# Two transformer layers in one program on eight cores: another order at block openings, in both row tails and in the time mixing, eight row buffers, and a first block whose R inputs are made by ScalarE and GpSimd

**Profile.** The page is one execution under the profiler, slowest core; times in us unless marked ns, Lnnn a source line. Parts: engine busy times, 40 slices in busy tenths (PEclk is TensorE's granted clock), DMA queues, the critical chain, the costliest instruction groups (busy, mean ns, idle before and its releaser), DMA issues.

```text
span 1471.9 us, 20790 instructions; the slowest of 8 cores (1454.4 to 1471.9 us)
## 1 busy us (share of the span) xinstructions
PE 1257.5 (85%) x6010; PEld 511.7 (35%) x6129; DVE 646.9 (44%) x1478; ACT 733.5 (50%) x1249; POOL 255.7 (17%) x276
## 2 busy tenths in 40 slices
...
GB/s 147 84 15 16 15 15 1 64 52 1 47 82 134 76 155 82 171 145 118 112 0 147 147 66 185 15 73 72 29 72 129 124 156 66 58 152 77 1 87 28
DMA packets 48257, 118.35 MB, mean 80 GB/s; under 512 B 20624, under 2 KB 25104, under 8 KB 42774
## 3 DMA queue, kind: packets, MB, share of 16 engines
...
## 4 chain that ended last, share of the span: by engine, by line
PE 67%; DVE 12%; issue 9%; ACT 5%; DMA 4%; POOL 1%; SPq 1%; DVEq 0%; ACTq 0%; POOLq 0%; another core or an unknown queue 0%
PE SL L1163 11%; PE SL L1175 8%; PE CX L430 8%; PE P L390 6%; PE SL L1477 5%; PE SL L406 5%; PE P L1175 4%; PE CX L1175 4%; PE P L503 4%; PE P L383 3%; DVE XL L1551 2%; DVE CXS L930 2%; PE CX L1163 2%; PE P L1163 2%; PE SL L503 2%
## 5 line engine op out<-in xcount | busy, mean ns | idle before, releaser
L1163 PE MATMUL SL<-XT,W 128*128 128x512 bf16 x746 | 170.1, 381 | 8.8 <-ACT XT L566 5.0
L633 ACT ACTIVATE PB<-SL 128x1024 bf16<-128x1024 f32 x140 | 138.9, 1016 | 48.3 <-PE SL L406 45.9
L630 ACT ACTIVATE PB<-SL,BSP 128x512 bf16<-128x512 f32 (+1 forms) x240 | 133.3, 619 | 43.4 <-PE SL L406 42.0
L390 PE MATMUL P<-XB,WQK 128*128 128x512 bf16 x496 | 137.9, 386 | 17.3 <-DMA XB<-xT 16.5
L406 PE MATMUL SL<-QK 64*128 64x512 bf16 (+3 forms) x640 | 117.4, 363 | 14.6 <-ACT PB L633 7.8
L1175 PE MATMUL SL<-W,H 128*128 128x512 bf16 x502 | 119.3, 392 | 0.7 <-issue 0.2
L1234 ACT ACTIVATE H<-SL,CP 128x512 bf16<-128x512 f32 x96 | 65.6, 688 | 94.7 <-PE SL L1163 93.6
L1163 PEld LDWEIGHTS SL<-XT,W 128*128 128x128 bf16 x768 | 74.4, 98 | 95.0 <-issue 9.5
L430 PE MATMUL CX<-PB,VTHI 128*128 128x512 bf16 (+3 forms) x313 | 89.8, 369 | 18.8 <-DVE CXS L930 12.2
L1321 DVE SCALAR_TENSOR_TENSOR XE<-SL,STATS,XE 128x512 f32<-128x512 f32 x16 | 11.7, 749 | 195.9 <-PE SL L1175 133.2
L923 DVE CAST QK<-P 128x512 bf16<-128x512 f32 x64 | 44.2, 690 | 113.3 <-PE P L390 110.7
...
## 6 DMA issues: line engine op xcount, KB each, us to landing
...
```

Of the source, the lines that this page charges most:

```text
L390: mm = e.matmul(out, k.WQK[:, w0:w0 + 128], k.XB[c][:, b * 512:b * 512 + 512], start=(c == 0), stop=(c == NC - 1))
L630: ac = e.activation(pb[:, i * 512 + lo:(i + 1) * 512], sl[:, i * 512 + lo:(i + 1) * 512], AF.Exp, scale=0.125, bias=k.BSP[:, b:b + 1])
L633: ac = e.activation(pb, sl, AF.Exp, scale=0.125)
L1163: mm = e.matmul(P[up_bank(l, i)], w[:, q + c * 128:q + c * 128 + 128], k.XTS[l][b][:, c * 512:c * 512 + 512], start=(c == 0), stop=(c == N ...
```

**Old kernel.**

| what | us |
|---|---|
| three runs | 1470.09, 1492.33, 1570.58 (median 1492.33) |
| the profiled execution, its own time | 1473.78 |
| span of its slowest core, first to last instruction | 1471.9 |
| spans of the eight cores | 1454.4 to 1471.9 |
| PE busy in that span | 1257.5 (85%) |
| ACT, DVE, POOL busy | 733.5, 646.9, 255.7 |

**Task.**

```
x = layernorm(x + attention(x))        # 16 heads of 64, causal, a linear distance bias, softmax, Wo
x = layernorm(x + routed_ffn(x))       # the 1024 tokens with the highest score x.w_router go through
                                       # gelu(x W1 + b1) W2 + b2, times sigmoid(score), and are added
xx = x shifted by one token
k, v, r = (x*m + xx*(1-m)) @ W.T       # m = time_mix_k, time_mix_v, time_mix_r; one W each
y = wkv(k, v)                          # recurrence over time: decayed sums of e^k v and e^k, their ratio
x = layernorm(x + (sigmoid(r) * y) @ Wo.T)
x = layernorm(where(score(x) > 1024th score, gelu(x W1 + b1) W2 + b2, x))
```

**Modification.**

1. At a block opening PE does the projections and the Wo half of the step first and then the context.
2. There are eight row buffers for layer 0, in space that the QK weights and the last part of x leave; tiles 0 to 7 are loaded at once, 8 to 15 as `LOAD_AT` says.
3. In the tail of layer 0 `turn` comes between the Wo halves 25 and 28; the two last `spread_out` of either layer move behind the second and the sixth gelu of the FFN.
4. In the tail of layer 1 the slots come before all Wo halves; the attributes of tiles 0 to 11 are made when tile 11 is scored; POOL scales the gathered rows before it loads two weight groups.
5. The second halves of RTA and KTA are loaded in the FFN, behind scatters 3 and 5.
6. In the first mixing block PE writes each difference a second time, to bank 6; ACT multiplies it by the R factor into a buffer E and POOL adds the shifted copy. DVE keeps K and V. All other R inputs stay on DVE.
7. `LERPS` makes the inputs one unit earlier from unit 3 on; the difference alternates between two banks up to input 13.
8. `SPREAD_LAG`, `COPY_LAG`, `COMPARE_LAG` and `COUNT_LAG` go up by one half unit; tiles 8 to 11 come at half units 51, 53, 54, 55 instead of 52, 53, 55, 56.

The core of the diff:

```diff
-        self.XS = [[at(f"XS0{i}", 36416 + 4096 * i, D) for i in range(5)],
+        self.XS = [[at(f"XS0{i}", o, D) for i, o in enumerate(
+            (36416, 40512, 44608, 48704, 52800, 134784, 138880, 65088))],
...
-        return i % 5
+        return i if i < 8 else (0, 1, 2, 3, 4, 0, 1, 2)[i - 8]
...
     for n in range(NSTEP):
         if n + 2 < NSTEP:
             score(n + 2)
-        if n > 0:
+        opens = n > 1 and ORDER[n - 1][2] == 0
+        if n > 0 and not opens:
             context(n - 1)
         for i in range(done, FILLED[n]):
             project(i)
...
             wo_half(e, k, 0, kk)
+        if opens:
+            context(n - 1)
...
+    if l == 0:
+        turn_out(e, k, l, 0, 0)
+        turn_out(e, k, l, 0, 1)
+        row_square(e, k, l, 12)
+        turn_out(e, k, l, 0, 2)
+        row_square(e, k, l, 13)
+        turn_out(e, k, l, 0, 3)
+        row_scale(e, k, l, 12)
+        row_square(e, k, l, 14)
+        row_scale(e, k, l, 13)
+        row_square(e, k, l, 15)
+        row_scale(e, k, l, 14)
+        row_scale(e, k, l, 15)
...
+        row_square(e, k, l, 12)
+        row_square(e, k, l, 13)
+        row_scale(e, k, l, 12)
+        turn_out(e, k, l, 0, 0)
+        row_square(e, k, l, 14)
+        turn_out(e, k, l, 0, 1)
+        row_scale(e, k, l, 13)
+        turn_out(e, k, l, 0, 2)
+        row_square(e, k, l, 15)
+        turn_out(e, k, l, 0, 3)
...
-    spread_out(e, k, l, 6)
-    row_scale(e, k, l, 15)
-    spread_out(e, k, l, 7)
-    if l == 1:
-        row_norm_scalar(e, k, 14)
-        row_norm_scalar(e, k, 15)
+        row_scale(e, k, l, 15)
...
+def rows_rest_scalar(e, k, l, i):
+
+    if i == 1:
+        spread_out(e, k, l, 6)
+    if i == 5:
+        spread_out(e, k, l, 7)
+    if l == 1 and i in (3, 7):
+        row_norm_scalar(e, k, 14 if i == 3 else 15)
...
+    for b in (5, 6, 7):
+        e.wait_ge(s[f"xb{b}_out"], 16)
...
+LOAD_AT = {1: 8, 3: 9, 4: 10, 5: 11, 6: 12, 9: 13, 10: 14, 11: 15}
...
-    for i in range(5):
+    for i in range(8):
         load_rows(e, k, 0, i)
     for i in range(NT):
         store_rows(e, k, 0, i)
-        if i >= 1 and i + 4 < NT:
-            load_rows(e, k, 0, i + 4)
+        if i in LOAD_AT:
+            load_rows(e, k, 0, LOAD_AT[i])
...
         if l == 0 and j == 3:
             load_half(e, k.RTA, k.rtd, 0, s.rtl_in)
+            load_half(e, k.RTA, k.rtd, 1, s.rth_in)
         if l == 0 and j == 4:
             for i in range(3):
                 e.wait_ge(s[f"so{i}_out"], 16)
                 e.wait_ge(s[f"sx{i}_out"], 16)
             load_half(e, k.KTA, k.ktd, 0, s.ktl_in)
             load_half(e, k.VTA, k.vtd, 1, s.vth_in)
+        if l == 0 and j == 5:
+            e.wait_ge(s.so3_out, 16)
+            e.wait_ge(s.sx3_out, 16)
+            load_half(e, k.KTA, k.ktd, 1, s.kth_in)
...
+LERPS = [(8,), (9,), (10,), (11, 12)] + [(u + 9,) for u in range(4, 23)] + [()] * 9
+
+
+def dd_bank(i):
+    return 4 + i % 2 if i < 14 else 4
+
+
 SCALE_LAG, SCORE_LAG, NORM_LAG = 3, 4, 5
-SPREAD_LAG, COPY_LAG, COMPARE_LAG, COUNT_LAG = 5, 6, 7, 11
+SPREAD_LAG, COPY_LAG, COMPARE_LAG, COUNT_LAG = 6, 7, 8, 12
 
 
 def half_unit(i):
 
-    return 16 * (i // 4 + 1) + 4 + ((0, 3, 6, 9) if i < 8 else (0, 1, 3, 4))[i % 4]
+    return 16 * (i // 4 + 1) + 4 + ((0, 3, 6, 9) if i < 8 else (-1, 1, 2, 3))[i % 4]
...
-        before = i - 2 if i < NC else i - 1
+        before = i - 2 if i < 15 else i - 1
         if before >= 0:
             e.wait_ge(s.lerp_v, before + 1)
-            if not on_vector(before):
-                e.wait_ge(s.lerp_p, on_pool(before))
-        out = P[4 + i % 2 if i < NC else 4]
+        out = P[dd_bank(i)]
         e.matmul(out, k.IDB, k.XTM[:, c, 16:528], start=True, stop=False)
         e.matmul(out, k.IDM, k.XTM[:, c, 15:527], start=False, stop=True).then_inc(s.dd_mm, 1)
+        if not on_vector(i):
+            if i > 0:
+                e.wait_ge(s.lerp_p, i)
+            e.matmul(P[6], k.IDB, k.XTM[:, c, 16:528], start=True, stop=False)
+            e.matmul(P[6], k.IDM, k.XTM[:, c, 15:527], start=False, stop=True).then_inc(s.dr_mm, 1)
...
+        for i in LERPS[u]:
+            difference(i)
 
...
-    for kk in range(24, 27):
-        wo_half(e, k, l, kk)
     if l == 1:
         for j in range(12):
             slot_mm(e, k, 1, 0, j)
-    for kk in range(27, 30):
-        wo_half(e, k, l, kk)
-    turn(e, k, l, 0, 0)
-    wo_half(e, k, l, 30)
-    turn(e, k, l, 0, 1)
-    wo_half(e, k, l, 31)
-    turn(e, k, l, 0, 2)
-    turn(e, k, l, 0, 3)
+        for kk in range(24, 29):
+            wo_half(e, k, l, kk)
+        turn(e, k, l, 0, 0)
+        for q in range(3):
+            wo_half(e, k, l, 29 + q)
+            turn(e, k, l, 0, 1 + q)
+    else:
+        wo_half(e, k, l, 24)
+        wo_half(e, k, l, 25)
+        turn(e, k, l, 0, 0)
+        turn(e, k, l, 0, 1)
+        wo_half(e, k, l, 26)
+        turn(e, k, l, 0, 2)
+        wo_half(e, k, l, 27)
+        turn(e, k, l, 0, 3)
+        for kk in range(28, 32):
+            wo_half(e, k, l, kk)
...
         for i in tiles_at(hu, SCORE_LAG):
             row_score(e, k, 1, i)
+            if i == 11:
+                attributes(e, k, 1, 0, 12)
...
+        e.wait_ge(s.dr_mm, i + 1)
+        if i > 1:
+            e.wait_ge(s.lerp_g, i - 1)
+        e.activation(k.E[i % 2], P[6], AF.Identity, scale=k.CP[:, 88 + c:89 + c]).then_inc(s.lerp_p, 1)
...
+        e.wait_ge(s.lerp_p, i + 1)
+        e.tensor_tensor(k.XL[0][2][:, i * 512:i * 512 + 512], k.E[i % 2], k.XTM[:, i, 15:527],
                         ALU.add).then_inc(s.lerp_g, 1)
...
-        carry(u + NC - 1)
+        for i in LERPS[u - 1] if u > 0 else (NC - 1,):
+            carry(i)
         if u == 0:
             for j in range(8):
                 e.wait_ge(s[f"sx{j}_out"], 16)
             e.wait_ge(s.xtb0_in, 128)
             e.wait_ge(s.xtb1_in, 128)
-            load_half(e, k.KTA, k.ktd, 1, s.kth_in)
-            load_half(e, k.RTA, k.rtd, 1, s.rth_in)
             e.dma_start(out=k.OTB, in_=k.otd).then_inc(s.ot_in, 16)
...
     gather_slots(e, k, 1, 0)
+    e.wait_ge(s.y_g, NU)
+    scale_slots(e, k, 1, 0)
     load_w(e, k, 1, 5, k.w1d[1][5])
     load_w(e, k, 1, 6, k.w1d[1][6])
-    scale_slots(e, k, 1, 0)
```

More of the change, by code:

```diff
@@ L55 @@
     "ktl_in kth_in vtl_in vth_in rtl_in rth_in ot_in dec_a st_set col_set xtb0_in xtb1_in carry "
[L56 removed]
+    "dd_mm dr_mm lerp_p lerp_v lerp_g proj_mm ek_done eku_done ekv r_done le_done scan_b scan_a den num "
     "st_cp lnd ladd rec y_g "
@@ L896, in rows_tail_vector @@
     row_score(e, k, l, 14)
-    row_compare(e, k, l, 12)
     row_score(e, k, l, 15)
-    for i in range(13, NT):
+    for i in range(12, NT):
         row_compare(e, k, l, i)
@@ L1096, in attn_sync @@
         store_rows(e, k, 0, i)
-        if i >= 1 and i + 4 < NT:
-            load_rows(e, k, 0, i + 4)
+        if i in LOAD_AT:
+            load_rows(e, k, 0, LOAD_AT[i])
 def stored(e, k, l, last):
-    for b in range(5):
+    for b in range(8):
         times = [xs_no(l, i)[1] for i in range(last + 1) if xs_no(l, i)[0] == b]
@@ L1235, in ffn_scalar @@
                      bias=k.CP[:, b1 + hc:b1 + hc + 1], scale=1.0).then_inc(s.h_done, 1)
+        rows_rest_scalar(e, k, l, i)
         if 27 <= i < 31:
@@ L1427, in on_vector @@
 def on_vector(i):
-    return R_ON_VECTOR
+    return i >= NC
 def on_pool(i):
@@ L1503, in mix_tensor @@
                     else:
-                        e.wait_ge(s.lerp_g, on_pool(u + kc))
+                        e.wait_ge(s.lerp_v, u + kc + 1)
                 one(pj, kc)
@@ L1508, in mix_tensor @@
                 rows(2 * u)
-        if u + NC < NU:
-            difference(u + NC)
+        for i in LERPS[u]:
+            difference(i)
 def rows_tail_tensor(e, k, l):
@@ L1545, in lerp @@
         prev, cols = k.XTM[:, c, 15:527], slice(c * 512, c * 512 + 512)
-        dd = P[4 + i % 2 if i < NC else 4]
+        dd = P[dd_bank(i)]
         e.wait_ge(s.dd_mm, i + 1)
@@ L1598, in mix_vector @@
         unit(u)
-        if u + NC < NU:
-            lerp(u + NC)
+        for i in LERPS[u]:
+            lerp(i)
         rows(2 * u + 1)
```

42 lines of the change are left out of this document (4 added, 38 removed), and 3 rows, old and new, of the table SEMAPHORES.

**Predicted.** PE bounds the attention's middle; chains through DVE, ACT and POOL pace the late attention, mixing and layer 1's tail. Gains 11.5 + 5 + 4.5 + 6 + 0.5 + 10.5 + 9 = 47 gave 1426.8 us, range 1404 to 1460.

**Effect.** New time over old: 0.971, so faster.

The changed kernel takes 1428.15 us (median of 4 runs, 1426.35 to 1430.6); the profiled execution took 1426.35. Against the runs of the kernel before on the same chip the ratio is 0.971 (95% interval 0.968 to 0.974), so it is faster by 2.6 to 3.2%. Executions in which one die ran at a lower clock are left out of all comparisons here. The forecast was 1426.8. Its parts did not come out as well as its sum.

A forecast was written before the change was run, and what follows sets the result against it.

The forecast's parts named there:

- A: Attention's block openings: projections and Wo halves first cover PE's waits for the copy of CX; gain 11.5 us.
- B: Late attention, layer 0: eight row buffers remove DVE's wait for a load and PE's behind it; gain 5 (3.9 to 9).
- C: Tail of layer 0: earlier turns and later spreads remove waits for turned rows and a gelu; gain 4.5 (2 to 7.7).
- D1: Start of the mixing: KTA and RTA halves loaded earlier gain 6 (3 to 8); R by ACT and POOL gains 0.5.
- D2: Mixing: inputs one unit ahead and later spreads remove PE's waits, less a new copy wait; gain 10.5 (0 to 36.4).
- E: Tail of layer 1: earlier slots and attributes bring the gather 6.6 us sooner and remove waits; gain 9 (3 to 14).
- rival 5: Mixing: PE waits 7.9 for the copy to R at all six pairs, then runs slower; about 1495, chance 0.04.
- Rival 1: Attention and mixing: the rings give gains back, openings 5, mixing 0; sum 20.4, about 1453 us, chance 0.23.

The follow-up runs named there:

- e5: Changed kernel with spreads, copies, comparisons and counts half a unit earlier again and tiles 8 to 11 at their old half units: 1439.7 us.
- e6: Changed kernel with the K, V and R inputs eight units ahead as before, keeping the new lags: 1433.1 us.
- e7: Changed kernel with all R inputs on DVE, so without ACT's and POOL's part in the first mixing block: 1430.0 us.
- e9: Changed kernel with the second halves of KTA and RTA loaded in unit 0 of the mixing again: 1429.2 us.
- e1: Changed kernel with the old order at the block openings (context first, then projections): 1435.3 us.
- e2: Changed kernel with five row buffers of layer 0 and the old loading order: 1427.5 us.
- e10: Changed kernel with the old orders of layer 1's tail on PE, ACT and POOL, and attributes of tiles 0 to 11 behind the mixing: 1439.6 us.
- e8: Changed kernel with COPY_LAG 6 instead of 7, so ACT copies the spread scores to R at once: 1415.7 us.

**Why the sum was right and which parts were not.**

| part | predicted gain | cost of undoing it |
|---|---|---|
| A, openings | 11.5 | 7.2 |
| B, row buffers | 5 | -0.6 |
| C, tail of layer 0 | 4.5 | 7.0 |
| D1, halves of KTA and RTA | 6 | 1.0 |
| D1, R by ACT and POOL | 0.5 | 1.8 |
| D2, inputs and lags | 10.5 | 4.9 + 11.5 |
| E, tail of layer 1 | 9 | 11.4 |
| sum | 47 | 44.2 |

The profiled executions differ by 47.4 (1473.78 and 1426.35), the medians by 42.5 (about 1470.7 against 1428.15). The undone edits add up to 44.2, close to either. That is no proof that they are the whole account, since they are not independent: in the mixing e5, e6, e7 and e9 cost 15.3, 6.3, 3.7 and 2.3, 27.6 together, in a stage that became 18.7 shorter. Against the table three terms of the forecast were too large by 14.9 in all (A 4.3, B 5.6, D1's loads 5.0) and four too small by 12.1 (C 2.5, R 1.3, D2 5.9, E 2.4). That these nearly cancel is luck, and so is a sum that lies within 1.4 us of the measured time.

**A failed in its main step.** "If ACT is the pace from opening to opening, some comes back: 5 to 14" has the right rival, but not its lowest end: of the 10 that was taken, 1.5 was left. Two of the prediction's own signs say so: the waits for PB grew by 7.5 and not by at most 4, and the stretch shrank by less than 5. What should have been read is the timeline: ACT is busy 78% on average, and 2.1 us of reciprocal work stand just behind each opening, which an average doesn't show. The late openings, priced at 1.5, gave 5.0: the price left out the clock behind the stop.

**B was right in the wait and wrong in its price.** No core waits for a load with eight buffers, and three or four of eight do with five. But "3.9 to 9, I take 5" priced the wait of the one core in the rows at full length and more: it is worth 1.2 or 1.3 us in the mean over the cores and nothing in the time. In the earlier trace rows it stood beside a stop at an opening, and the slowest core is not like the others: between the copies at 489.48 and 541.04 it took 51.6 us, the mean of the eight 49.2. Of the 4.2 that this mean fell (to 45.0) the buffers alone bring 0.9 (e1, 48.3) and the openings alone 2.1 (e2, 47.1).

**C** was right in mechanism and too small. `up` starts as PE's own work allows, the gelu wait is gone, and the new waits that I took off (some 3.2) came as 2.79 and 0.90.

**E** was right in one half. The gelu wait is gone. But "the turned rows are there when PE's own work ends" failed: PE still waits 3.95 for them, where it had waited 5.08, and the gather came 2.8 us sooner and not 6.6. By e10 the way up to `up` gained 5.1 and the FFN behind it 5.7.

What both prices left out are the rows at 1.2 GHz behind each stop, 1.7 us for eight matmuls (3.57 against 1.89); that fits the size of what is missing, but was not measured by itself.

**D1's loads failed.** The step "what is late next is ACT and the numerator of unit 0, so 3 to 8" priced the next wait by nothing and took a value near the top. The numerator was the next, and it left 1.0 in time and 2.3 in the mixing.

**D1's R** had its value within its bounds. By the trace POOL's addition takes 1.16 and one of DVE's instructions 0.66. The Trainium skill, "GPSIMD Engine Reference", section 4.1, gives such work to VectorE because GpSimd is about twice as slow for two inputs; on the price the trace agrees (1.16 against 0.66). For this place the measurement decides the other way, by 1.8 us: DVE's inputs of the first block took 14.3 us (841.30 to 855.58) and not 15.89, and POOL sat idle between its additions.

**D2** came out at 16.4 if e5 and e6 may be added. The new wait for the copy was foreseen, with the right cause, and came at 13.8 in four, 2.9 to 3.75 each where the signs had 1 to 3. Too small was the trust in the waits for the scores: e5 shows 11.5 of them as real time. The sign named for it (DVE's wait for V below 20) held, at 8.1. Of rival 5, PE waits for R at four pairs and not at six, at half its price.

Rival 1 ("the rings give it back") was right for A's middle and for the loads and wrong for the mixing as a whole. Of A's 13.3 us of waits all but 1.5 came back, of e8's 9.5 none, of e6's 11.6 half. In the two clear cases the difference is whether the engine waited for is itself busy without a break up to the next meeting point (ACT behind an opening), or merely has its work in an unlucky order (ACT at the copy).
